# FP4 rounding by a scaled absolute value on ScalarE, with joint block scales for x and the FFN hidden

**Trace summary.** One profiled execution on the slowest core, in us unless ns is written; L12 is line 12 of the kernel. 1 busy time (PEld: TensorE's weight loads), 2 busy tenths in 40 slices (PEclk: granted clock), 3 DMA queues, 4 the chain that ended last, 5 costly groups with the idle time before them and its releaser, 6 DMA issues.

```text
span 1359.4 us, 27297 instructions
## 1 busy us (share of the span) xinstructions
PE 1299.2 (96%) x8036; PEld 657.4 (48%) x8036; DVE 1106.9 (81%) x2677; ACT 813.8 (60%) x1761; POOL 226.9 (17%) x314
## 2 busy tenths in 40 slices
PE   6799999999997999989999999999999999999998
PEld 4577777777774333333333333343333333334337
DVE  7979998989887799678878878988878887898603
ACT  2454454444442766766766676676666666666782
POOL 4634344444440000000000000000000000000002
PEclk9999999999998999999999999999999999999999
DMA  6022221211110700710340070070042026000003
GB/s 220 12 56 43 59 59 44 51 36 35 36 36 20 90 2 2 84 14 2 45 54 2 6 95 2 2 94 5 3 64 36 2 28 71 3 2 2 1 1 124
DMA packets 74492, 52.47 MB, mean 39 GB/s; under 512 B 54398, under 2 KB 68502, under 8 KB 74350
## 3 DMA queue, kind: packets, MB, share of 16 engines
q1 hardware_dynamic: 74350, 50.69, 21.7%
HBM read 33.51 MB, written 16.78 MB: 37 GB/s over the span
## 4 chain that ended last, share of the span: by engine, by line
PE 82%; DVE 8%; DMA 4%; issue 3%; ACT 2%; POOL 1%; SPq 0%; DVEq 0%; ACTq 0%; POOLq 0%
PE bank L862 18%; PE bank L814 17%; PE bank L843 15%; PE bank L691 10%; PE bank L723 6%; DMA arena<-neg_rows 4%; PE bank L684 4%; PE bank L925 2%; PE bank L676 2%; DVE chunk_max L1244 2%; PE bank L846 2%; PE bank L717 1%; ACT arena L1075 1%; DVE bank L1249 1%; PE bank L831 1%
## 5 line engine op out<-in xcount | busy, mean ns | idle before, releaser
L1075 ACT ACTIVATE arena<-bank 128x512 f32<-128x512 f32 (+3 forms) x1280 | 590.9, 543 | 269.2 <-PE bank L843 146.7
L1244 DVE TENSOR_REDUCE chunk_max<-bank 128x1 f32<-128x512 f32 x768 | 504.3, 685 | 70.3 <-PE bank L814 64.8
L814 PE MATMUL bank<-arena 99*128 99x512 bf16 (+3 forms) x1212 | 424.7, 355 | 8.8 <-DVE chunk_max L1249 5.7
L843 PE MATMUL bank<-arena 102*128 102x512 bf16 (+3 forms) x1280 | 409.4, 351 | 17.0 <-DMA arena<-neg_rows 10.7
L862 PE MATMUL bank<-arena 128*32 128x512 f32 (+3 forms) x2560 | 303.5, 546 | 1.6 <-ACT o_t L1085 1.5
L814 PEld LDWEIGHTS bank<-arena 99*128 99x128 bf16 x1212 | 115.7, 97 | 330.8 <-DVE chunk_max L1244 161.8
L1249 DVE CUSTOM_DVE_ANT_0 bank<-bank,mask_row 128x128 f32<-128x128 f32 (+3 forms) x512 | 249.5, 496 | 26.4 <-PE bank L814 22.6
L843 PEld LDWEIGHTS bank<-arena 102*128 102x128 bf16 x1280 | 124.9, 98 | 108.6 <-ACT arena L1075 37.5
L547 POOL CAST neg_parts<-neg_max 128x16 bf16<-128x16 f32 x32 | 9.5, 297 | 823.5 <-DVE neg_max L1263 823.5
L846 PE MATMUL bank<-mask_col,ident_b 128*128 128x128 bf16 x512 | 105.1, 221 | 0.0
L723 PE MATMUL bank<-wd_t,arena 128*128 128x256 f32 x384 | 91.2, 385 | 0.9 <-ACT arena L1021 0.9
(11 more groups left out here) (126 smaller groups left out, 1290.9 us busy)
## 6 DMA issues: line engine op xcount, KB each, us to landing
arena<-qk_scratch SPq DMA_DIRECT2D x84, 256.0 KB
qk_scratch<-arena SPq DMA_DIRECT2D x96, 128.0 KB, 2.2
out_dram<-x_all SPq DMA_DIRECT2D x8, 512.0 KB, 2.9
arena<-qk_scratch SPq DMA_DIRECT2D x48, 64.0 KB, 3.0
x_all<-in_L_attn_x_dram SPq DMA_DIRECT2D x1, 2304.0 KB, 14.5
x_all<-in_L_attn_x_dram SPq DMA_DIRECT2D x1, 1536.0 KB, 10.0
arena<-neg_rows SPq DMA_DIRECT2D x96, 4.0 KB
arena<-alibi_dram SPq DMA_DIRECT2D x8, 96.0 KB
```

The costliest lines, as they stand in the source:

```text
L814: nc.tensor.matmul(ring_ps[slot][:, 0:keys], q_t[i][0:ROWS_MAX, h, t * P:(t + 1) * P], k_t[i][0:ROWS_MAX, h, c * GROUP:c * GROUP + keys], ...
L843: last = nc.tensor.matmul(score_ps[h][:, off:GROUP], k_t[i][0:ROWS_EXP, h, kb * P:(kb + 1) * P], q_t[i][0:ROWS_EXP, h, g * GROUP + off:(g ...
L1075: nc.scalar.activation(probs[step % 2][:, h, off:GROUP], score_ps[h][:, off:GROUP], ACT.Exp).then_inc(exped, 1)
L1244: V.tensor_reduce(dst, scores[:, 0:keys], AX.X, ALU.max).then_inc(taken, 1)
```

**Timings so far.**

| what | value |
|---|---|
| device time, median of 3 (lowest, highest) | 1358.78 us (1358.66, 1358.86) |
| profiled execution, its own time | 1361.15 us |
| profiled execution, span of the trace | 1359.4 us |
| TensorE matmul busy | 1299.2 us, 96% |
| VectorE busy | 1106.9 us, 81% |
| ScalarE busy | 813.8 us, 60% |
| GpSimd busy | 226.9 us, 17% |
| chain that ended last, share of the span | PE 82%, DVE 8%, DMA 4%, issue 3%, ACT 2%, POOL 1% |

**Computes.**

```python
def fp4_quant_dequant(x):
    xb = x.reshape(shape[:-1] + (shape[-1] // BLOCK, BLOCK))
    scale = jnp.max(jnp.abs(xb), axis=-1, keepdims=True) / 6.0
    scale = jnp.maximum(scale, jnp.float32(1e-12))
    xn = xb / scale
    idx = jnp.searchsorted(_MID, jnp.abs(xn))
    q = _GRID[idx] * jnp.sign(xn) * scale
    return q.reshape(shape)
def fp4_linear(x, w):
    return jnp.einsum('bsk,nk->bsn', fp4_quant_dequant(x), fp4_quant_dequant(w))
...
gate = fp4_linear(x, w_gate)
y = fp4_linear(x, w_up)
h = jax.nn.silu(gate) * y
return fp4_linear(h, w_down)
...
xn = _layernorm(x, axis=-1)
x = x + attention(xn, ...) + ffn(xn, w_gate, w_up, w_down)
```

**Modification.** The rounder is now |value| times 2^22, clamped from below at 1.5 times 2^22. ScalarE makes the scaled absolute value; where VectorE adds and subtracts, the clamp is in the same instruction; where GpSimd does, a tensor_scalar of its own makes the clamp first. VectorE's bitwise step and its step of maximum and product are gone, for x, for the hidden and for the weights. The block scales of x and of the hidden of one tile step lie side by side and are made by three instructions instead of six. In the order of work: the clamp, sum, difference and last product of w_down are done by GpSimd behind its x steps of tile 0; the early item of place 1 is taken behind VectorE's difference, not before it; rest_of_qk keeps its place behind the hidden's scaling.

```diff
-EXPONENT, HALF_BIT = 0x7F800000, 0x00400000
 ROUNDER = 2.0 ** 22
-CHAIN = 11
-W_CHAIN = CHAIN - 1
-X_FIRST, X_LAST = 2, 8
-X_DVE, X_POOL = X_LAST - X_FIRST + 1, CHAIN - X_LAST
-FLOORED = 8
-H_DVE = CHAIN - 1
+CHAIN = 10
+POOL_PIECES = ("gate_end", "up_end", "down")
+def steps_of(piece):
+    return [step for step in range(10) if step != 6 or piece in POOL_PIECES]
+def w_chain(piece):
+    return len(steps_of(piece))
+TOP, UP, NEG_SCALE, INVERSE = 2, 3, 4, 5
+X_FLOORED = 7
+X_DVE, X_POOL = 2, 4
+FLOORED = 7
+H_DVE = 6
+SCALES = 3
...
+                ins = engine.activation(rnd, src, ACT.Abs, scale=ROUNDER)
             elif step == 6:
-                ins = engine.tensor_scalar(rnd, rnd, 1.5, ROUNDER, ALU.max, ALU.mult)
+                ins = engine.tensor_scalar(rnd, rnd, 1.5 * ROUNDER, None, ALU.max)
+            elif step == 7 and w in POOL_PIECES:
+                ins = engine.tensor_tensor(src, src, rnd, ALU.add)
             elif step == 7:
-                ins = engine.tensor_tensor(src, src, rnd, ALU.add)
+                ins = engine.scalar_tensor_tensor(src, rnd, 1.5 * ROUNDER, src, ALU.max, ALU.add)
+            elif step == 8 and w in POOL_PIECES:
+                ins = engine.tensor_tensor(src, rnd, src, ALU.subtract)
             elif step == 8:
-                ins = engine.tensor_tensor(src, rnd, src, ALU.subtract)
+                ins = engine.scalar_tensor_tensor(src, rnd, 1.5 * ROUNDER, src, ALU.max, ALU.subtract)
             elif step == 9:
                 ins = engine.tensor_tensor(nat, src, spread(neg), ALU.mult)
             ins.then_inc(w_step[w], 1)
-        ON_POOL = (4, 7, 8, 9)
+        ON_POOL = (4, 6, 7, 8, 9)
...
             def x_chain(s, i, step):
-                if step == X_LAST + 1:
-                    pool.wait_ge(x_step, (s + 1) * X_DVE)
+                if step == X_FLOORED:
+                    pool.wait_ge(x_rounder, s + 1)
                 else:
-                    pool.wait_ge(x_late, s * X_POOL + step - 1 - X_LAST)
-                if step == 9:
+                    pool.wait_ge(x_late, s * X_POOL + step - X_FLOORED)
+                if step == X_FLOORED:
+                    ins = nc.gpsimd.tensor_scalar(xr[i], xr[i], 1.5 * ROUNDER, None, ALU.max)
+                elif step == 8:
                     ins = nc.gpsimd.tensor_tensor(xw[i], xw[i], xr[i], ALU.add)
-                elif step == 10:
+                elif step == 9:
                     ins = nc.gpsimd.tensor_tensor(xw[i], xr[i], xw[i], ALU.subtract)
                 else:
                     if not isinstance(s, int) or s >= 2:
                         pool.wait_ge(xq_turned, s - 1)
-                    ins = nc.gpsimd.tensor_tensor(blocks(xq[i]), blocks(xw[i]), spread(x_small[i][:, 2, :]), ALU.mult)
+                    ins = nc.gpsimd.tensor_tensor(blocks(xq[i]), blocks(xw[i]), spread(small[i][:, 2, 0:XB]), ALU.mult)
                 ins.then_inc(x_late, 1)
-            for step in range(X_LAST + 1, CHAIN + 1):
+            for step in range(X_FLOORED, CHAIN + 1):
                 x_chain(0, 0, step)
             for piece in ("gate_end", "up_end"):
                 for step in ON_POOL:
                     quantise_weight(nc.gpsimd, piece, step)
-            for step in range(X_LAST + 1, CHAIN + 1):
+            for step in range(X_FLOORED, CHAIN + 1):
                 x_chain(1, 1, step)
-            for step in ON_POOL[:-1]:
-                quantise_weight(nc.gpsimd, "down", step)
+            quantise_weight(nc.gpsimd, "down", ON_POOL[0])
...
                 if s == 0:
-                    quantise_weight(nc.gpsimd, "down", ON_POOL[-1])
+                    for step in ON_POOL[1:]:
+                        quantise_weight(nc.gpsimd, "down", step)
...
+            def round_x(s, i):
+                act.wait_ge(x_step, (s + 1) * X_DVE)
+                nc.scalar.activation(xr[i], xw[i], ACT.Abs, scale=ROUNDER).then_inc(x_rounder, 1)
...
                 prep_copy(a_t[:, m, :], lambda ps: ps[0:RANK, 0:E], LORA_SCALE)
+            quantise_weight(nc.scalar, "gate", 5)
+            round_x(0, 0)
+            quantise_weight(nc.scalar, "gate_end", 5)
             for m, dst in enumerate((wqk_t[:, :, 0:E], wqk_t[:, :, E:2 * E], wv_t, wp_t)):
+                if m == 2:
+                    quantise_weight(nc.scalar, "up", 5)
+                    quantise_weight(nc.scalar, "up_end", 5)
+                    round_x(1, 1)
...
             def floor_h(s):
-                act.wait_ge(h_step, s * H_DVE + FLOORED - 1)
-                nc.scalar.activation(hr, hr, ACT.Relu, bias=floor_bias[:], scale=ROUNDER).then_inc(h_floored, 1)
+                act.wait_ge(h_step, s * H_DVE + 3)
+                nc.scalar.activation(hr, hw, ACT.Abs, scale=ROUNDER).then_inc(h_floored, 1)
...
                 if floor:
+                    if s - 1 < TILES - 2:
+                        round_x(s + 1, 1 - i)
                     floor_h(s - 1)
...
             tile_step(-1, 1, 0, before=False, this=False, floor=False, ahead=False)
+            quantise_weight(nc.scalar, "down", 5)
             std_of(1)
...
             def x_chain(s, i, step):
-                top, up, neg, inv = (x_small[i][:, r, :] for r in range(4))
-                if step == X_FIRST:
+                if step == TOP:
                     dve.wait_ge(xn_ready, s + 1)
+                    ins = V.tensor_reduce(small[i][:, 0, 0:XB], blocks(xn[i]), AX.X, ALU.max, apply_absolute_value=True)
                 else:
-                    dve.wait_ge(x_step, s * X_DVE + step - X_FIRST)
-                if step == 4 and (not isinstance(s, int) or s >= 2):
-                    dve.wait_ge(x_late, (s - 1) * X_POOL)
-                if step == 2:
-                    ins = V.tensor_reduce(top, blocks(xn[i]), AX.X, ALU.max, apply_absolute_value=True)
-                elif step == 3:
-                    ins = V.tensor_scalar(up, top, NUDGE / FP4_MAX, FP4_TINY * NUDGE, ALU.mult, ALU.max)
-                elif step == 4:
-                    ins = V.tensor_scalar(neg, top, -1.0 / FP4_MAX, -FP4_TINY, ALU.mult, ALU.min)
-                elif step == 5:
-                    ins = V.reciprocal(inv, up)
-                elif step == 6:
-                    ins = V.tensor_tensor(blocks(xw[i]), blocks(xn[i]), spread(inv), ALU.mult)
-                elif step == 7:
-                    ins = V.tensor_scalar(xr[i].bitcast(I32), xw[i].bitcast(I32), EXPONENT, HALF_BIT, ALU.bitwise_and, ALU.bitwise_or)
-                elif step == 8:
-                    ins = V.tensor_scalar(xr[i], xr[i], 1.5, ROUNDER, ALU.max, ALU.mult)
+                    ins = V.tensor_tensor(blocks(xw[i]), blocks(xn[i]), spread(small[i][:, 3, 0:XB]), ALU.mult)
                 ins.then_inc(x_step, 1)
-            def h_chain(s, step):
-                top, up, neg, inv = (h_small[:, r, :] for r in range(4))
+            def h_chain(s, i, step):
                 if step == 1:
-                    if not isinstance(s, int) or s >= 1:
+                    if s >= 1:
                         dve.wait_ge(h_step, s * H_DVE)
                     dve.wait_ge(silu_done, s + 1)
                     dve.wait_ge(up_done, s + 1)
                     ins = V.tensor_tensor(hw, up_ps[:, 0:HIDDEN], silu, ALU.mult)
-                elif step == FLOORED + 1:
+                elif step == TOP:
+                    dve.wait_ge(h_step, s * H_DVE + 1)
+                    ins = V.tensor_reduce(small[i][:, 0, XB:], blocks(hw), AX.X, ALU.max, apply_absolute_value=True)
+                elif step == 6:
+                    ins = V.tensor_tensor(blocks(hw), blocks(hw), spread(small[i][:, 3, XB:]), ALU.mult)
+                elif step == 8:
                     dve.wait_ge(h_floored, s + 1)
+                    ins = V.scalar_tensor_tensor(hw, hr, 1.5 * ROUNDER, hw, ALU.max, ALU.add)
+                elif step == 9:
+                    dve.wait_ge(h_step, s * H_DVE + 4)
+                    ins = V.scalar_tensor_tensor(hw, hr, 1.5 * ROUNDER, hw, ALU.max, ALU.subtract)
                 else:
-                    dve.wait_ge(h_step, s * H_DVE + step - (1 if step <= FLOORED else 2))
-                if step == 2:
-                    ins = V.tensor_reduce(top, blocks(hw), AX.X, ALU.max, apply_absolute_value=True)
-                elif step == 3:
-                    ins = V.tensor_scalar(up, top, NUDGE / FP4_MAX, FP4_TINY * NUDGE, ALU.mult, ALU.max)
-                elif step == 4:
-                    ins = V.tensor_scalar(neg, top, -1.0 / FP4_MAX, -FP4_TINY, ALU.mult, ALU.min)
-                elif step == 5:
-                    ins = V.reciprocal(inv, up)
-                elif step == 6:
-                    ins = V.tensor_tensor(blocks(hw), blocks(hw), spread(inv), ALU.mult)
-                elif step == 7:
-                    ins = V.tensor_scalar(hr.bitcast(I32), hw.bitcast(I32), EXPONENT, HALF_BIT, ALU.bitwise_and, ALU.bitwise_or)
-                elif step == 9:
```

(103 more changed lines are left out.)

**Effect.** Slower: a run takes 1.2% more time than it did.

The changed kernel took 1376.26 us (median; 1374.27 to 1379.67) where the kernel before took 1358.82 us beside it: 1.0121 times as long, 95% interval 1.0101 to 1.0142. The profiled execution took 1375.79 us, with a span of 1374.1 us against 1359.4 us, 14.7 us more. VectorE was busy for 1074.1 us instead of 1106.9 us: the work was taken away, and the time went up.

What follows compares the result with a forecast made beforehand. TensorE was taken to set the pace in the tiles, so VectorE's savings lie off the path; 2 us lost at w_down's turning and a few tenths elsewhere, net about +2.2 us, gave 1361.0 us, range 1356.5 to 1366.0.

Steps and rivals of the forecast that it cites:

- w_down ready at about 72 us, x of tile 2 at about 60 us: Start-up, GpSimd: x some 4 us earlier, then about 12 us of w_down passes, so w_down is ready at about 72 us.
- Two microseconds lost at the start: Preparation: w_down's turning, which began at 69.95 us, begins about 2 us later, swallowing the 4 us gained on x.
- the longer idle time might leave TensorE at the lower clock: Start-up: TensorE's longer idle time may leave it at the lower clock for some of the next work; no size given.
- The early item has 1.2 us of room and loses 0.87 of it: Tiles: the early item's maximum, ended 238.82, needed 240.04 us, now waits for one more VectorE step of 0.87 us.
- The feared 0.3 us in each of some 26 tiles: Tiles, strongest way to a slower end: ScalarE hands over late, 0.3 us lost per tile, for about 1369 us.
- a few tenths: Start and last two tiles: a few tenths of a us more or less beside the 2 us lost in preparation.
- The attention units are untouched: Attention units: not touched by the change, so the end can move only in the preparation and at the hand-overs.

**Why the prediction was wrong.**

The forecast was 1361.0 us, from 1356.5 to 1366.0; the measured time is 1376.26 us, 1.0121 times that of the kernel before. The largest single cause that the runs show is the new order at the start: GpSimd finishes w_down only after its x of tile 2, TensorE idles for 11 us, comes back at the lower clock, and is 5.7 us late by its first down products, of 14.7 us by which the profiled execution is longer. With those steps alone put back in their old place TensorE was 1.1 us late there, and the loss fell from 1.0121 (1.0101 to 1.0142; 1.0115 in a second measurement) to 1.0071 (1.0045 to 1.0096) times the kernel before. The new place of the early item, a score chunk woven into the tiles, gave away 3.8 us, against 2.8 us that the saved work won. The attention units, whose code did not change, lost 7.9 us, more than the start, but from more than one cause, and only a part of that is explained. The whole times alone do not rank the causes: with w_down's steps put back, with the early item put back and with VectorE's program filled up to its old number of recorded instructions the ratio was 1.0071, 1.0075 and 1.0080; the ranking is that of the traces.

1. **w_down ready at about 72 us, x of tile 2 at about 60 us: right, the first with luck.** They came at 72.4 and 58.4 us. TensorE's 4.47 us wait for x shrank to 0.37 us and was swallowed whole, as forecast. But x came 5.9 us earlier instead of some 4, and GpSimd's four passes, put at about 12 us, took 14.1 us; the two errors nearly cancel. The clamp, thought shorter than 3.23 us, took 4.39 us. The Trainium skill, in "GPSIMD Engine Reference", section 4.1, says of work with one input that GpSimd is roughly at line rate. This case's trace does not agree, since VectorE made a tensor_scalar of the same shape in 0.89 us.

2. **Two microseconds lost at the start: the term that was mis-sized.** The turning of w_down began 2.5 us later, but the term was 5.7 us. That the longer idle time might leave TensorE at the lower clock was said, but no number was given for it. The granted clock was 0.66 on average from 60 to 85 us, against 0.86 before, and 0.50 from 72 to 80 us; the first eight gate products took 4.04 us instead of 2.37 us. From the start of the turning to the first down products it took 9.9 us instead of 6.75 us, and these 3.1 us are what the prediction left without a number. The Trainium skill, in "TensorE: Matmul & The Clock Gate", section "What's actually happening", says that the slow clock of 1.2 GHz is the state of rest and that activity brings 2.4 GHz. The trace agrees: the 0.50 stood right behind 10.99 us of idle time. In the kernel before with w_down delayed alone, by 2.2 us, the down products began 3.7 us later and the kernel took 1.0047 times as long (1.0031 to 1.0063): there too more was lost than the delay.

3. **The early item has 1.2 us of room and loses 0.87 of it: right for an ordinary tile, wrong for two.** TensorE may refill the early item's bank only when VectorE has taken its maximum, which now stands behind VectorE's difference. In a tile in the middle 0.5 us of room was left, though the difference took 1.30 us there instead of 0.87. The feared 0.3 us in each of some 26 tiles did not come. But in one tile, where ScalarE loads a table for the square root, TensorE waited 0.90 us where it had not waited before, and in the last but one 2.43 us instead of 0.9, where the difference took 1.73 us instead of 1.24. With the early item alone put back before the difference, the stretch from the first down products to the first attention output took 372.8 us instead of 376.6 us. The kernel before had 375.6 us, so the saved VectorE work is worth 2.8 us in the tiles, and the item's new place gave away 3.8 us. The prediction had "a few tenths" for both together, and the net, 1.0 us, hides two larger numbers.

4. **"The attention units are untouched": the step that failed.** No line of them changed, and the prediction put nothing there, but from the first to the last of ScalarE's 32 copies of the output tile, which serve as their clock, they took 874.9 us instead of 867.0 us, 7.9 of the 14.7 us. Three theories were tried. The new addresses of the small tensors alone (the kernel before with them) gave 869.9 us there and 1.0016 times the whole time (1.0002 to 1.0031); coming later alone (w_down delayed, old addresses) gave 870.0 us. Neither explains what the changed kernel has beyond 870 us. The third is the place of the units' code in VectorE's program, which had 197 instructions less ahead of it. With 197 idle instructions put in, the changed kernel had 872.4 us in the units against 875.9 us without them on the same chip, and 1374.19 us (six executions, 1370.64 to 1375.34) against 1377.83 us (four, 1376.46 to 1380.81) in all. What is shown is that the shorter program moves stalls of some 0.35 us: at seven items (chunks that VectorE works off) in each of the three passes of the units' loop VectorE started earlier or later in all four traces with the shorter program, and at none of them with the idle instructions. The one stall that was followed makes 1.1 us at most in three passes. How much of the 3.6 us is the price of the program's place is not shown: 2.4 us of the difference in the units lie between the 17th and the 19th copy, where the granted clock from 920 to 940 us was 0.83 without and 0.91 with the idle instructions, and two variants without idle instructions had 0.91 there too.

In the profiled pair 5.7 us (start), 3.8 us (early item) less 2.8 us (saved work) and 7.9 us (units) make 14.6 of the 14.7 us. The 7.9 us are not taken apart in full. Of them 2.1 us came before the 17th copy, 4.6 us between the 17th and the 19th, and 1.2 us behind. The 4.6 us go with the clock, 0.83 from 920 to 940 us against 1.00 in the kernel before; in that stretch TensorE waited 3.4 us instead of 2.2 us for the rows of negated maxima. The two variants of the kernel before, on another chip, had 0.91 there and took 2.3 us longer than the kernel before as well; so the one trace of the kernel before was a favourable one in this place, and so much of the 7.9 us need not come from the change. ScalarE's and GpSimd's programs also changed in length (37 and 35 instructions more); whether that costs time in the units was not tried.

**What to carry to other kernels.**

When a step moves to a slow engine that runs its program in order, ask which transfer or weight now stands behind which tile, and price the idle time of the main engine with the lower clock that follows it, not only with its own length. Work taken off an engine that does not set the pace is worth what the few tight hand-overs give (2.8 us in the tiles here), and a reordering that looks harmless in the average tile can cost as much in the first, the last, or the one with a table load. A part that is not edited can still change in time when the program ahead of it gets shorter; compare the duration of unedited stretches first, and look at the granted clock in them before a difference of a few us is put down to the change.

**What was new about the hardware.**

- A stall of 0.35 us in VectorE's issue, at a masked score chunk once per pass of the loop, with nothing to wait for: VectorE's wait for the bank had ended 0.47 us before the item began, in the kernel before 0.13 us. Together with six other such shifts per pass it appeared in all four traces in which 197 instructions of VectorE were missing ahead of the loop, and 197 idle ones moved all of them back. The Trainium skill, in "Runtime: NRT & Kernel Launch", section "Instruction fetch mechanics", says that each engine streams its program in blocks by a DMA queue, and that crossing a block boundary is mostly hidden. By that page the stall could be such a boundary; the traces show that it depends on the position of the loop in the program, not that it is a fetch.
- GpSimd's tensor_scalar of 128x1408 in fp32 took 4.39 us, longer than its tensor_tensor of the same shape with 3.15 us, and some five times VectorE's tensor_scalar of the same shape with 0.89 us.
- While GpSimd made its sum over w_down (128x1408), VectorE's product of 128x256 took 2.87 us; in a tile without such passes it took 0.43 us.
